# A delta-rule attention and gated FFN kernel on 8 cores: the FFN's first job among the last attention tiles, the last group tile by tile, and loads ahead and in pieces

**Profile.** One profiled execution on the slowest core, in us unless ns is written; L12 is line 12 of the kernel. 1 busy time (PEld: TensorE's weight loads), 2 busy tenths in 40 slices (PEclk: granted clock), 3 DMA queues, 4 the chain that ended last, 5 costly groups with the idle time before them and its releaser, 6 DMA issues.

```text
span 3216.9 us, 38872 instructions; the slowest of 8 cores (3198.1 to 3216.9 us)
## 1 busy us (share of the span) xinstructions
PE 3015.0 (94%) x14544; PEld 1397.9 (43%) x14544; DVE 624.4 (19%) x1226; ACT 485.6 (15%) x992; POOL 190.6 (6%) x305
## 2 busy tenths in 40 slices
PE   6887999999999999999999999998899899799995
PEld 4554444444444444444444444443344344344442
DVE  3563222222221222222221101100001101101102
ACT  3453111111111111111110000000000000000001
POOL 3121000000000000000000000000000000000000
PEclk9998999999999999999999999999899899899997
DMA  8753677676765556566563222223644955945853
GB/s 170 151 151 79 153 162 164 148 177 157 183 153 135 168 157 180 173 178 175 178 171 74 64 47 48 53 55 113 216 151 147 324 163 150 326 155 151 257 152 129
DMA packets 168853, 493.73 MB, mean 153 GB/s; under 512 B 13792, under 2 KB 38624, under 8 KB 157920
## 3 DMA queue, kind: packets, MB, share of 16 engines
q1 hardware_dynamic: 131376, 315.07, 29.8%
q0 software_dynamic: 37296, 176.18, 26.8%
HBM read 482.80 MB, written 125.83 MB: 189 GB/s over the span
## 4 chain that ended last, share of the span: by engine, by line
PE 82%; DMA 12%; issue 2%; DVE 2%; ACT 1%; POOL 0%; SPq 0%; DVEq 0%; ACTq 0%; POOLq 0%
PE pF L611 26%; PE pF L574 24%; PE pF L581 24%; DMA w3t_b<-w 6%; DMA ring_b<-w2h 3%; PE pF L563 3%; DMA w2i_b<-w 2%; PE pF L365 1%; DMA xT_s<-xpT 1%; DMA wallf_s<-wall 0%; PE pF L362 0%; PE pF L594 0%; PE pF L490 0%; PE pF L493 0%; DVE fst_s L888 0%
## 5 line engine op out<-in xcount | busy, mean ns | idle before, releaser
L574 PE MATMUL pF<-xn2T_b,w1t_b 128*128 128x512 bf16 x4096 | 932.7, 381 | 29.2 <-DMA w3t_b<-w 29.2
L581 PE MATMUL pF<-xn2T_b,w3t_b 128*128 128x512 bf16 x4096 | 925.8, 379 | 0.0
L574 PEld LDWEIGHTS pF<-xn2T_b,w1t_b 128*128 128x128 bf16 x4096 | 401.3, 98 | 517.4 <-issue 45.5
L581 PEld LDWEIGHTS pF<-xn2T_b,w3t_b 128*128 128x128 bf16 x4096 | 400.7, 98 | 483.4
L611 PE MATMUL pF<-ring_b,hidA_b 128*128 128x512 bf16 x2048 | 448.9, 383 | 43.3 <-DMA ring_b<-w2h 43.3
L611 PE MATMUL pF<-ring_b,hidB_b 128*128 128x512 bf16 x2048 | 444.8, 380 | 14.5 <-DMA ring_b<-w2h 14.5
L851 DVE TENSOR_TENSOR hst_b<-silu_b,pF 128x512 bf16<-128x512 f32 x192 | 132.0, 688 | 1138.2 <-PE pF L581 1138.2
L611 PEld LDWEIGHTS pF<-ring_b,hidA_b 128*128 128x128 bf16 x2048 | 201.5, 99 | 290.4 <-issue 53.2
L1083 ACT ACTIVATE silu_b<-pF 128x512 f32<-128x512 f32 x256 | 152.9, 597 | 1095.3 <-PE pF L574 1095.3
L611 PEld LDWEIGHTS pF<-ring_b,hidB_b 128*128 128x128 bf16 x2048 | 200.8, 98 | 258.1 <-issue 18.0
L1072 ACT ACTIVATE w2o_b<-pF 128x512 bf16<-128x512 f32 x256 | 143.8, 595 | 539.5 <-PE pF L563 539.4
(11 more groups left out here) (128 smaller groups left out, 971.7 us busy)
## 6 DMA issues: line engine op xcount, KB each, us to landing
ring_b<-w2h SPq DMA_DIRECT2D x256, 512.0 KB, 3.9
w1t_b<-w POOLq DMA_DIRECT2D x64, 512.0 KB, 6.4
w3t_b<-w POOLq DMA_DIRECT2D x64, 512.0 KB, 9.6
w2i_b<-w POOLq DMA_DIRECT2D x64, 512.0 KB, 8.9
w2a<-w2o_b SPq DMA_DIRECT2D x64, 512.0 KB, 8.3
w2i_b<-w2a SPq DMA_DIRECT2D x64, 512.0 KB, 6.0
w2h<-w2o_b SPq DMA_DIRECT2D x64, 512.0 KB, 3.5
hidd<-hst_b SPq DMA_DIRECT2D x64, 384.0 KB, 9.5
```

The costliest lines, as they stand in the source:

```text
L574: m = t.matmul(pG[j % 2][:], w1t[:, o + dt * 128:o + (dt + 1) * 128], xn2T[:, dt * TH + tb * 512:dt * TH + tb * 512 + 512], start=(dt == 0 ...
L581: m = t.matmul(pU[j % 2][:], w3t[:, o + dt * 128:o + (dt + 1) * 128], xn2T[:, dt * TH + tb * 512:dt * TH + tb * 512 + 512], start=(dt == 0 ...
```

**Timings so far.**

| what | value |
|---|---|
| time, median of 3 (lowest to highest) | 3227.56 us (3223.82 to 3542.34) |
| the profiled execution's own time | 3218.66 us |
| its span (slowest core; the others from 3198.1) | 3216.9 us |
| PE busy | 3015.0 us, 94% |
| DVE, ACT, POOL busy | 624.4, 485.6, 190.6 us |
| mean granted TensorE clock, core 0 | 0.975 |
| attention with its own tokens, 170 to 262 us | PE busy 79.68 us of 92 |
| FFN jobs | first product starts at 286.62 us, last ends at 2228.48 us |
| last product of all ends | 3179.42 us |
| last DVE instruction ends, then the last store | 3212.74 us, then 3216.9 us |

**Computes.**

```python
# x: (4, 4096, 2048); K = 64, V = 128, H = 8192
# attention, on layernorm(x)
q, k, v = x @ Wq, x @ Wk, x @ Wv
beta, delta = sigmoid(x @ Wb + bb), softplus(x @ Wd + bd)
S = bt[:, :, None] * S + dt[:, :, None] * kv      # for each token
ot = einsum('bk,bkv->bv', qt, S)
out = einsum('btv,vd->btd', outs, Wo)
# FFN, on layernorm(x)
hidden = silu(x @ W1.T) * (x @ W3.T)
hidden = fwht(hidden)                             # length 8192, scaled by 1/sqrt(8192)
out = einsum('bsh,dh->bsd', hidden, W2)
# the whole
x = x + layernorm(attention(layernorm(x)))
x = x + layernorm(ffn(layernorm(x)))
```

**Patch.** TensorE's program does the FFN's first job (chunk 0, token block 0) in pieces in slots T = 32 and 33, between the last short products of attention; GpSimd issues the loads of the first two chunks of W1 and W3 in its pass T = 28. The banks of the gate and up products are renumbered for that. In the attention slots the short products stand later among the projection's pieces, and the two transposes of q and k stand ahead of the output's. The first six slots of the W2 ring are loaded at chunk 56 of the FFN's jobs. The hidden activations are loaded in 8 pieces of 1 MB each, each issued when its part of the buffer has been used (for the first block paced by the ring). In the last group TensorE does 20 of 64 chunks for all banks, and then 44 chunks bank by bank; for that, 16 of the group's 32 units of W2 are loaded during group 6 into the buffer that held the hidden activations of block 2, and the last 6 wait in the ring. The last four tiles are normalized straight from PSUM for the second half of their columns, in quarters, and stored in halves.

```diff
@@ -67,3 +67,3 @@
     pF = [ps(f"pF{i}", [128, 512], F32) for i in range(8)]
-    pG, pU, pW = (pF[0], pF[1]), (pF[2], pF[3]), pF[4:8]
+    pG, pU, pW = (pF[0], pF[2]), (pF[1], pF[3]), pF[4:8]
     pC = (pF[4], pF[5], pF[6], pF[7], pF[0], pF[1], pF[2], pF[3])
@@ -132,2 +132,6 @@
     mc = ExitStack()
+    mr = ExitStack()
+    stay = sb(mr, "stay_b", [128, 16 * D], BF16)
+    mr.close()
     hidA = sb(mc, "hidA_b", [128, NC * 512], BF16)
@@ -313,2 +321,8 @@
+    def rows_at(g, q):
+        if g == 7 and 10 <= q < 26:
+            return stay, q - 10
+        return ring, (g * 32 + q if q < 26 or g < 7 else 234 + q - 26) % NR
     xn2v = xn2T.rearrange("p (dt t) -> p dt t", dt=NDT)
@@ -495,2 +509,29 @@
+        def gate_up(j, w, bank, lo, hi):
+            o, tb = (j // 4 % 2) * D, j % 4
+            for dt in range(lo, hi):
+                m = t.matmul(bank[:], w[:, o + dt * 128:o + (dt + 1) * 128],
+                             xn2T[:, dt * TH + tb * 512:dt * TH + tb * 512 + 512],
+                             start=(dt == 0), stop=(dt == NDT - 1))
+            return m
+        def first_job(T, lo, hi):
+            if T == 2 * NT:
+                if lo == 0:
+                    t.wait_ge(s_w[0], 32)
+                    t.wait_ge(s_u, NT - 1)
+                    t.wait_ge(s_xv, 4)
+                    t.wait_ge(s_xa, 12)
+                m = gate_up(0, w1t, pG[0], lo, hi)
+                if hi == NDT:
+                    m.then_inc(s_ug, 1)
+            if T == 2 * NT + 1:
+                if lo == 0:
+                    t.wait_ge(s_u, NT)
+                m = gate_up(0, w3t, pU[0], lo, hi)
+                if hi == NDT:
+                    m.then_inc(s_ul, 1)
@@ -508,2 +549,4 @@
                 proj(T, 0, 2)
+            else:
+                first_job(T, 0, 2)
             if T == NT:
@@ -516,7 +559,7 @@
             if front:
-                proj(T, 2, 4)
+                proj(T, 2, 6)
+            else:
+                first_job(T, 2, 6)
             if chk:
                 decay_sums(T - 1)
-            if front:
-                proj(T, 4, 6)
             if T == NT:
@@ -527,11 +570,15 @@
             if front:
-                proj(T, 6, 8)
-            if out:
-                output_transpose(T - 2)
+                proj(T, 6, 10)
+            else:
+                first_job(T, 6, 10)
             if chk:
                 transposes(T - 1)
-            if front:
-                proj(T, 8, 10)
+            if out:
+                output_transpose(T - 2)
             if back:
                 normed(T - 3, 2)
+            if front:
+                proj(T, 10, 12)
+            else:
+                first_job(T, 10, 12)
             if chk:
@@ -539,3 +586,5 @@
             if front:
-                proj(T, 10, 14)
+                proj(T, 12, 14)
+            else:
+                first_job(T, 12, 14)
             if back:
@@ -548,2 +597,4 @@
                 proj(T, 14, NDT)
+            else:
+                first_job(T, 14, NDT)
@@ -570,16 +621,9 @@
                 j = 4 * c + tb
-                if j >= 2:
-                    t.wait_ge(s_silu, j - 1)
-                for dt in range(NDT):
-                    m = t.matmul(pG[j % 2][:], w1t[:, o + dt * 128:o + (dt + 1) * 128],
-                                 xn2T[:, dt * TH + tb * 512:dt * TH + tb * 512 + 512],
-                                 start=(dt == 0), stop=(dt == NDT - 1))
-                m.then_inc(s_ug, 1)
-                if j >= 2:
-                    t.wait_ge(s_mul, j - 1)
-                for dt in range(NDT):
-                    m = t.matmul(pU[j % 2][:], w3t[:, o + dt * 128:o + (dt + 1) * 128],
-                                 xn2T[:, dt * TH + tb * 512:dt * TH + tb * 512 + 512],
-                                 start=(dt == 0), stop=(dt == NDT - 1))
-                m.then_inc(s_ul, 1)
+                if j > 0:
+                    if j >= 2:
+                        t.wait_ge(s_silu, j - 1)
+                    gate_up(j, w1t, pG[j % 2], 0, NDT).then_inc(s_ug, 1)
+                    if j >= 2:
+                        t.wait_ge(s_mul, j - 1)
+                    gate_up(j, w3t, pU[j % 2], 0, NDT).then_inc(s_ul, 1)
                 for k in transform_products(j):
@@ -604,12 +648,15 @@
                 t.wait_ge(s_twa, 256)
-            elif g % 2 == 0:
-                t.wait_ge(s_hl, 16 * tb)
             def product(i, c):
-                o = ((g * 32 + c // 2) % NR) * D + (c % 2) * 1024 + (i % 2) * 512
+                buf, slot = rows_at(g, c // 2)
+                o = slot * D + (c % 2) * 1024 + (i % 2) * 512
                 h = c * 512 + (i // 2) * 128
-                return t.matmul(pC[i][:], hid[:, h:h + 128], ring[:, o:o + 512], start=(c == 0),
+                return t.matmul(pC[i][:], hid[:, h:h + 128], buf[:, o:o + 512], start=(c == 0),
                                 stop=(c == NC - 1))
-            for c in range(NC - 4):
+            split = NC - 4 if g < 7 else 20
+            for c in range(split):
+                if tb and g % 2 == 0 and c % 8 == 0:
+                    t.wait_ge(s_hl[c // 8], 16 * tb)
                 if c % 2 == 0:
@@ -624,4 +671,6 @@
                     if c == 0 and g == 0 and i == 4:
-                        t.wait_ge(s_silu, 4 * NC)
+                        t.wait_ge(s_silu, 4 * NC - 1)
+                        t.wait_ge(s_mul, 4 * NC - 1)
                     if c == 0 and g == 0 and i == 6:
+                        t.wait_ge(s_silu, 4 * NC)
                         t.wait_ge(s_mul, 4 * NC)
@@ -630,6 +679,8 @@
                     m.then_inc(s_ru, 1)
-            for U in (g * 32 + 30, g * 32 + 31):
+            if g == 7:
+                t.wait_ge(s_rs2, 16 * 16)
+            for U in (range(g * 32 + 30, g * 32 + 32) if g < 7 else range(234, 240)):
                 t.wait_ge(s_rl[U % NR], 16 * (U // NR + 1))
             for i in range(8):
-                for c in range(NC - 4, NC):
+                for c in range(split, NC):
                     m = product(i, c)
@@ -873,2 +924,4 @@
                 v.wait_ge(s_res, 4 * tb)
+            if g == 7:
+                continue
             for i in range(0, 8, 2):
@@ -877,2 +930,12 @@
                 v.tensor_copy(ffb[:, o:o + 512], pC[i][:]).then_inc(s_evv, 1)
+            if g == 6:
+                for ti in range(4):
+                    q = ti * 32
+                    v.wait_ge(s_evv, 4 * g + ti + 1)
+                    v.wait_ge(s_eva, 4 * g + ti + 1)
+                    for e in range(2):
+                        v.bn_stats(fst[:, q + 6 * e:q + 6 * e + 6],
+                                   ffb[:, ti * D + e * 512:ti * D + (e + 1) * 512]
+                                   ).then_inc(s_bn, 1)
             if g % 2 == 0:
@@ -899,2 +962,20 @@
+        for ti in range(4):
+            n, q = 12 + ti, ti * 32
+            for e in (2, 3):
+                v.wait_ge(s_acc, 8 * 7 + 2 * ti + e - 1)
+                v.bn_stats(fst[:, q + 6 * e:q + 6 * e + 6], pC[2 * ti + e - 2][:]).then_inc(s_bn, 1)
+            v.wait_ge(s_bn, 5 * 12 + 8 + 3 * ti + 2)
+            v.bn_aggr(fst[:, q + 24:q + 26], fst[:, q:q + 24]).then_inc(s_bn, 1)
+            v.wait_ge(s_fs, 3 * n + 2)
+            v.scalar_tensor_tensor(fst[:, q + 28:q + 29], fst[:, q + 24:q + 25], -1.0,
+                                   fst[:, q + 27:q + 28], OP.mult, OP.mult).then_inc(s_fs, 1)
+            for e in range(4):
+                v.wait_ge(s_zs, 4 * ti + e + 1)
+                o = (n % 2) * D + e * 512
+                f = ffb[:, ti * D + e * 512:ti * D + (e + 1) * 512] if e < 2 else pC[2 * ti + e - 2][:]
+                v.scalar_tensor_tensor(xl[:, o:o + 512], f, fst[:, q + 27:q + 28],
+                                       xl[:, o:o + 512], OP.mult, OP.add).then_inc(s_rz, 1)
     def scalar_program(s):
@@ -1115,2 +1198,16 @@
                              scale=fst[:, q + 27:q + 28]).then_inc(s_fa, 1)
+        for ti in range(4):
+            n, q = 12 + ti, ti * 32
+            s.wait_ge(s_bn, 5 * 12 + 8 + 3 * (ti + 1))
+            s.activation(fst[:, q + 26:q + 27], fst[:, q + 25:q + 26], AF.Ln,
+                         bias=epsb[:, 0:1]).then_inc(s_fs, 1)
+            s.wait_ge(s_fs, 3 * n + 1)
+            s.activation(fst[:, q + 27:q + 28], fst[:, q + 26:q + 27], AF.Exp,
+                         scale=-0.5).then_inc(s_fs, 1)
+            s.wait_ge(s_fs, 3 * n + 3)
+            s.wait_ge(s_xl[n % 2], 16 * (n // 2 + 1))
+            for e in range(4):
+                o = (n % 2) * D + e * 512
+                s.activation(xl[:, o:o + 512], xl[:, o:o + 512], AF.Identity,
+                             bias=fst[:, q + 28:q + 29]).then_inc(s_zs, 1)
@@ -1156,2 +1253,8 @@
                 load(T + 4)
+            if T == 2 * NT - 4:
+                for c in range(2):
+                    o = c * D
+                    g.dma_start(w1t[:, o:o + D], w1_d[c]).then_inc(s_w[c], 16)
```

(102 more changed lines are left out.)

**Effect.** The edit saved 2.8% of the run time.

The undisturbed executions of the changed kernel took 3135.17 and 3137.14 us, those of the kernel before 3223.82 and 3227.56 us: ratio 0.9722, 95% interval 0.9681 to 0.9764. The change makes the kernel 2.8% faster. The medians over four executions of each, 3247.65 us and 3290.45 us, contain some in which the cores of one die ran at a lower granted clock (0.87 to 0.95 in those of the changed kernel), whatever the kernel, and say little of the change.

The account below looks back on a forecast made before the run. The prediction took TensorE, 94% busy, to bound the kernel, with the change working on its few waits. Its terms summed as 3227.6 - 66 - 27 - 8 - 7 + 9 = 3128.6, so about 3130 us, range 3110 to 3160 us.

Parts of the forecast that it names:

- The term of 66 us: Down products, stretches from 2225, 2510 and 2745 us: losses of 30.8, 16.6 and 18.5 us, nearly all expected back.
- The term of 9 us: Last two groups, added time: 5 us lost to group 6's extra 8 MB, about 4 us waiting for the ring's last slot.
- The term of 27 us: Tail after the last product: 37.5 us shrinks to some 10 us by working tile by tile, 27 us saved.
- The terms of 8 us in attention and 7 us at the FFN's start: Attention: later short products hide most of 10.9 us of scaling waits, 8 us; first transform at 291 instead of 299.1 us, 7 us.
- the three parts: Attention with the FFN's start (8 and 7 us), down products (66 us less 9 us added), and the tail (27 us).

**Why the stated number was wrong, and which terms of the sum held.**

The prediction was 3130 us, range 3110 to 3160 us: a base of 3227.6 us less 99 us, a ratio of 0.970. The stated number failed in its base: that was the median of three executions of the kernel before, and the sum put nothing for long executions, of which one (3542 us) was already among the three. Over four executions the kernel before took 3290.45 us, 63 us more than the base, and the changed kernel 3247.65 us (3489, 3137, 3135 and 3358 us), 118 us above the forecast. What makes such executions long was not tried and stays open. The undisturbed ones, 3135 and 3137 us against 3224 and 3228 us, give a ratio of 0.9722 (0.9681 to 0.9764). There the mechanism of the main term held, and two terms were mis-sized: that nearly all of the 66 us of the down products come back (some 10 us did not), and the 9 us allowed for the last two groups (20 us were lost).

**Main cause of the gain.** The down products no longer lose their stream of W2. With the hidden activations put back into whole 8 MB loads, issued as before the change, the kernel took 3180 us instead of 3136 us: 44 of the 90 us between 3226 and 3136 us are the pieces, with the new wait that they brought (below) already taken off. In that run the whole load went in packets of 64 KB and W2's in packets of 2 KB, and the two queues got the same number: 112 each in 20 us, 7.34 MB against 0.23 MB. TensorE waited 13.6, 14.1 and 15.8 us in three blocks, part of the time after that at the lower clock (a mean of 0.86, 0.82 and 0.83 in those stretches of 45 to 50 us). Loading the ring's six slots before the last jobs is a smaller part: without it the kernel took 3147 to 3156 us, with one wait of 6.9 us.

**The term of 66 us: the down products lose them at the start of three blocks, and nearly all of it comes back.** Right in mechanism, about 10 us too much. The new order of GpSimd's loads made a new wait: a block's residual tiles were issued behind the last piece, which waits for the end of the block, and the first of them was there only 12.7 us after its issue at 2435 us. SyncE, which issues the ring's loads and the stores in one order, stood at that tile's store; the ring ran dry, and TensorE idled 3.8 us at 2455 us and the like in the next block. With the residual loads issued ahead of the pieces these waits were gone on all cores, and the down products took 6.7 us less in the trace. The two times of that run, 3128 and 3155 us, don't settle the gain in the whole. I looked for contention only and not for a chain through the order of two queues.

**The term of 9 us: group 6 loses 5 us by its extra loads, and the last group 4 us at the ring's last slot.** This term failed: the two groups took 240.8 us where the full pace is 220.7 us, so 20 us were lost instead of 9. The demand was seen rightly (22 MB went over in the 69 us from 2896 us on, 319 GB/s), but it was set against the ring's slack once and taken as covered. It showed as a row of short waits, 7.3 us in group 6 and 4.6 us ahead of the bank by bank part. The wait of 4.6 us is the 4 us that I forecast, but the larger waits cost more than their idle time, because the granted clock was 0.50 to 0.53 in the 2.3 to 3.3 us behind them: behind two waits of 2.4 and 2.5 us the products took 8.75 us for 32 and 5.30 us for 16, where 7.07 and 3.61 us are the full pace, and behind the one of 4.6 us 10.02 us for 32. Together that is 6.3 us, which the sum put at nothing. Spreading the same loads over more of the group gave back 4 us.

**The term of 27 us: the tail shrinks from 37.5 to some 10 us.** Right: 8.8 us, 28.7 us saved. But hardly anything of it is the reordering's gain. With the last group done like the others, and only the normalization from PSUM in quarters and the half stores kept, the tail was 27.2 us, groups 6 and 7 ran without a gap, and the whole took 3142 us, against 3136 us. So some 10 us of the tail come from the quarters and halves alone; bank by bank brought another 18.4 us (27.2 less 8.8) and its loads and its wait took 16.6 us back (906.9 less 890.3 us of down products). On the slowest cores the two kernels are equal from the first down product to the end, 922.5 us. The kernel's largest visible improvement at the end is, in its costly half, a draw.

**The terms of 8 us in attention and 7 us at the FFN's start.** Too small for attention, right for the start. The first transform starts 20.2 us earlier (mean of the cores). With the first job and its loads back behind attention it starts 12.1 us earlier, so the later places of the short products are worth 12.1 us and the place of the first job and its loads 8.1 us. The wait for the scaled output (10.9 us in 16 waits) fell to 0.6 us, and the wait for the decays (10.2 us in 12 waits, not in my sum) to 4.8 us in one; new waits of 4.5 us came at the transposes. At the start the number is right, but its second reason, that the first transform's rows load without the weights beside them, did not show as a shorter wait: TensorE waits 10.5 us for them (mean of the cores; 2.9 us before the change). What went is the wait for the first job's weights (7.4 us on the slowest core before the change) and the job's own products, which now stand in attention's slots; the wait that is left is the next thing to work on there. At the end of the FFN's jobs 15.3 us were left on the slowest cores and 17.8 us as the mean.

**The sum.** Forecast for the three parts: 15, 57 (66 less 9) and 27 us, 99 in all. Measured on the slowest cores of the two traces: 15.3, 37.4 and 28.7 us, 81.3 in all; the traced execution of the kernel before was 9 us below the base, so the times differ by 90 us. By the traces the whole shortfall is in the down products, and the two failed terms account for it: some 10 us at the starts of two blocks and some 11 us in groups 6 and 7 beyond the 9 that were allowed.

**What to carry to other kernels.**

A stream with a small stock is starved by the size of the other queue's packets, not only by its bytes: split a large background load and pace it by use, before making the stock larger. When loads are moved ahead in an in-order queue, follow what now stands behind them, through every engine that waits for it, to the queue that feeds the critical engine. And when work at the end is reordered to shorten the tail, price the transfers that the new order needs earlier; here 18 us of tail cost 17 us ahead of it.

**What the runs showed of the hardware.**

- Beside a load in 64 KB packets, a queue of 2 KB packets got one packet for each of the other's: 112 and 112 in 20 us, 0.23 MB against 7.34 MB, 3.8% of the DMA engines' time. Beside 8 KB packets in bursts it got 45.1% and 4.96 MB in 34 us. The DMA engines carried 354 GB/s for a core over 65 us (with the extra loads of group 6 spread over more of the group), and 334 GB/s over 55 us before the change (2495 to 2550 us).
- Short waits also cost slower products behind them: 1.7 us each behind two waits of 2.4 and 2.5 us (8.75 us for 32 products instead of 7.07, 5.30 us for 16 instead of 3.61) and 3 us behind one of 4.6 us. The granted clock in the 2.3 to 3.3 us behind these waits was 0.52, 0.53 and 0.50, the lower level; behind a wait of 1.3 us 16 products took the full pace's 3.61 us.
- In every run four cores start the down products some 15 to 20 us ahead of the other four (2190 to 2194 us and 2207 to 2213 us after the change, 2216 to 2221 us and 2234 to 2238 us before, where the ring's wait is in it). Which cores these are changes from run to run, but in all eight traces it is one core of each of the pairs 0 and 1, 2 and 3, 4 and 5, 6 and 7. Both cores of a pair run the same program, on the two halves of one sequence. What causes the difference was not tried.
